# Gate and up projections of a routed feed-forward: weight columns as the stationary operand, 256 tokens as the moving one

## The chip, the cores and the metric

The kernel runs on one core of one Trainium2 chip. The metric is the device time of one launch in microseconds (us); three runs are shown. The engines are named as in the profile: PE (TensorE matmul), PEld (TensorE weight load), DVE (VectorE), ACT (ScalarE), POOL (GpSimd), SP (SyncE, which issues the loads).

## The reference

Two layers act on 16 sequences of 128 tokens with 512 features. The first is cross-attention (16 query heads, 4 key heads, head size 128) with a residual. The second picks 16 of every 128 tokens, 256 in all, by a router score, and runs one transformer block over them alone. The diff touches the last part of that block:

```python
S = B * k                                  # 256 selected tokens
h2 = _rms_norm(x1, ln2_w)                  # 256 x 512
mlp = jax.nn.silu(h2 @ w_gate) * (h2 @ w_up) @ w_down      # inner size 2048
processed = x1 + mlp
gated = gate * processed + (1.0 - gate) * x
output = hidden_states.at[b, idx].set(gated.reshape(B, k, D))
```

## The kernel before, in words

Each fp32 operand of a product is held as a rounded high part and a low part (the rest), both float32r. `product` makes three matmuls of them: high by high, high by low, low by high. Every matmul has its own weight load. `turn` is four 128 x 128 transposes on PE, from SBUF to a PSUM bank. After a `turn`, ACT copies the bank to the high part (line 938) and DVE subtracts to get the low part (`low`, line 1211).

The 256 tokens are two blocks j = 0, 1 of 128 rows. `hT_hi` and `hT_lo` hold the normed rows turned: features on the partitions, shape [128, j, 4 chunks of features, 128 tokens]. The inner size 2048 is worked in FI = 4 pieces m of W = 512 columns. For each m there are three weight pieces of 1 MB: gate, up and down. A piece is loaded by SP into one of three `raw` buffers; ACT copies it to `wp_hi` (`split_high`), DVE subtracts one half of `wp_lo` and POOL the other half (line 832), both called `split_low`. Four slots of `wp` rotate: a split waits until the piece four before it has been used up (`used_up`).

Before, for each m and j, `gate_rows` and `up_rows` make a row tile of 128 tokens by 512 columns: the turned tokens are stationary, 512 weight columns move, 12 matmuls each. ACT takes tanh of the gate bank (line 1196). DVE makes silu (line 1658) and multiplies by the up bank (line 1662) into `act_row` (the buffer `turned`). `turn_inner` turns that tile, ACT and DVE split it into `fqT_hi[:, j]` and `fqT_lo[:, j]`, and `down` multiplies by `w_down` and accumulates in the banks `f_W[j]` over all m (24 matmuls of 512 per m).

All order is written out by hand and each engine runs its own list in order. On PE: turn of h block 0, gate(0,0), turn of h block 1, up(0,0), gate(0,1), up(0,1); then for m = 0..3: gate(m+1, both j), turn_inner(m), up(m+1, both j), down(m). For the last piece the turns of m = 3 stand inside down(2), between j = 0 and j = 1. On ACT for each m: two tanh, the splits `split_mlp(m)` (the last of the three waits for gate(m+1) to end), then the two high copies; a high copy of (m, j) waits for down(m-1, j). On DVE for each m: silu, product, silu, product, the three low halves of the weights, then the two low parts of the activations; at m = 0 two gating operations (line 1676) follow. After the last down, DVE makes the final rows (line 1681) and POOL scatters them to the output.

Of the kernel before, what the change touches and what calls it, by code (L numbers as in the profile page):

```python
# [5 lines left out]
def xattn_then_routed_ffn(  # L6
# [48 lines left out]
    P = 128  # L55
    NB, S, D = x.shape
    DC = D // P
# [8 lines left out]
    NSEL = NB * PICK  # L66
    NJ = NSEL // P
# [8 lines left out]
    FI = w_gate.shape[1] // W  # L76
    NSLOT = 4
# [50 lines left out]
    def p_gate(m):  # L128
        return P_MLP if m == 0 else P_MLP + 3 * m - 1

    def p_up(m):
        return p_gate(m) + 1
# [12 lines left out]
    with ctx:  # L145
        def sem(name):
            return ctx.enter_context(nc.semaphore(name))

        def sb_in(stack, name, shape, dt=fp32):
            return stack.enter_context(nc.sbuf_tensor(name, shape, dt))  # L150

        def split_in(stack, name, shape):
            return (sb_in(stack, name + "_hi", shape, f32r), sb_in(stack, name + "_lo", shape, f32r))
# [93 lines left out]
        with ExitStack() as st:  # L247
            wp_hi = [sb_in(st, f"wp_hi{i}", [P, 4, W], f32r) for i in range(NSLOT)]
            wp_lo = [sb_in(st, f"wp_lo{i}", [P, 4, W], f32r) for i in range(NSLOT)]

            raw.append(sb_in(st, "raw2", [P, 4, W]))
            hT_hi, hT_lo = split_in(st, "hT", [P, NJ, DC, P])
            fkT_hi, fkT_lo = split_in(st, "fkT", [P, FKV, NSEL])
            fv_hi, fv_lo = split_in(st, "fv", [P, NJ, FKV * HD])
            fqT_hi, fqT_lo = split_in(st, "fqT", [P, NJ, QUAD, P])
# [31 lines left out]
        act_row = turned  # L287
# [15 lines left out]
        f_proj = [b_q, b_y]  # L303
        f_T, f_T2, f_S, f_O = b_qT, b_pT, b_s, b_o
        f_W = [b_xT, b_s2]
# [109 lines left out]
        hT_lo_done = sem("hT_lo_done")  # L415
# [28 lines left out]
        gated = sem("gated")  # L444
        upped = sem("upped")
        tanh_done = sem("tanh_done")
        silu_done = sem("silu_done")
        act_done = sem("act_done")
        act_turned = sem("act_turned")
        aT_hi_done = sem("aT_hi_done")  # L450
        aT_lo_done = sem("aT_lo_done")
        mlp_done = sem("mlp_done")
# [9 lines left out]
        def wait(eng, s, n):  # L462

            if not isinstance(n, int) or n > 0:
                eng.wait_ge(s, n)
# [22 lines left out]
        def split_mlp(m):  # L488
            return range(P_MLP + 4 + 3 * m, min(P_MLP + 4 + 3 * (m + 1), NP))
# [446 lines left out]
        def _(act):  # L936
            def copy(dst, src):
                return act.activation(dst, src, ACT.Copy)  # L938
# [138 lines left out]
            def split_high(n):  # L1077
                act.wait_ge(raw_loaded[RAW_OF[n]], 16 * NTH_RAW[n])
                if n >= NSLOT:

                    act.wait_ge(*used_up[n - NSLOT])
                copy(wp_hi[n % NSLOT][:], raw[RAW_OF[n]][:]).then_inc(piece_hi, 1)
# [108 lines left out]
            for m in range(FI):  # L1191
                for j in range(NJ):
                    act.wait_ge(gated, NJ * m + j + 1)

                    wait(act, act_done, NJ * (m - 1) + j + 1)
                    act.activation(tanh_row[j][:], f_proj[j][:], ACT.Tanh, scale=0.5).then_inc(tanh_done, 1)
                for piece in split_mlp(m):
                    split_high(piece)
                for j in range(NJ):
                    act.wait_ge(act_turned, NJ * m + j + 1)  # L1200

                    wait(act, mlp_done, NJ * (m - 1) + j + 1)
                    copy(fqT_hi[:, j].rearrange("p h t -> p (h t)"), (f_T, f_T2)[j][:]
                         ).then_inc(aT_hi_done, 1)


# [1 line left out]
        def _(dve):  # L1208
            def low(dst, src, hi):

                return dve.tensor_tensor(dst, src, hi.bitcast(fp32), ALU.subtract)  # L1211
# [370 lines left out]
            for n in range(FQ):  # L1582
# [20 lines left out]
                for i, (heads, col) in enumerate(SCORE_TILES):  # L1603
                    width = W // heads
                    bank = (f_S, f_T2, f_T)[i]
# [47 lines left out]
            for m in range(FI):  # L1653
                for j in range(NJ):
                    dve.wait_ge(tanh_done, NJ * m + j + 1)

                    wait(dve, act_turned, NJ * (m - 1) + j + 1)
                    dve.scalar_tensor_tensor(act_row[j][:], tanh_row[j][:], 1.0, f_proj[j][:],
                                             ALU.add, ALU.mult).then_inc(silu_done, 1)
                    dve.wait_ge(silu_done, NJ * m + j + 1)  # L1660
                    dve.wait_ge(upped, NJ * m + j + 1)
                    dve.scalar_tensor_tensor(act_row[j][:], act_row[j][:], 0.5, (f_S, f_O)[j][:],
                                             ALU.mult, ALU.mult).then_inc(act_done, 1)
                for piece in split_mlp(m):
                    split_low(piece)
                for j in range(NJ):
                    dve.wait_ge(aT_hi_done, NJ * m + j + 1)
                    low(fqT_lo[:, j].rearrange("p h t -> p (h t)"), (f_T, f_T2)[j][:],
                        fqT_hi[:, j].rearrange("p h t -> p (h t)")).then_inc(aT_lo_done, 1)
                if m == 0:  # L1670

                    dve.wait_ge(attn_copied, NJ)
                    dve.wait_ge(g_made, 2)
                    dve.wait_ge(gathered_base, 16 * NJ)
                    for j in range(NJ):
                        dve.scalar_tensor_tensor(attn_row[j][:], attn_row[j][:], gate[:, j:j + 1], base[j][:],
                                                 ALU.mult, ALU.add).then_inc(attn_gated, 1)
# [8 lines left out]
        def _(pe):  # L1686
            def product(dst, left, right, start, stop):

                pe.matmul(dst, left[0], right[0], start=start, stop=False)  # L1689
                pe.matmul(dst, left[0], right[1], start=False, stop=False)  # L1690
                return pe.matmul(dst, left[1], right[0], start=False, stop=stop)  # L1691

            def turn(dst, src, n=4):

                for i in range(n):
                    last = pe.transpose(dst[:, i * P:(i + 1) * P], src[:, i * P:(i + 1) * P], ident[:])
                return last
# [175 lines left out]
            def turn_h(i):  # L1873
                pe.wait_ge(hn_made, i + 1)
                turn((f_T, f_T2)[i % NJ], hn_row[i % NJ]).then_inc(h_turned, 1)
# [13 lines left out]
            def piece_rows(n, c):  # L1889
                return wp_hi[n % NSLOT][:, c, :], wp_lo[n % NSLOT][:, c, :]  # L1890

            def project(bank, j, n):

                for c in range(DC):
                    last = product(bank[:], (hT_hi[:, j, c, :], hT_lo[:, j, c, :]), piece_rows(n, c),
                                   c == 0, c == DC - 1)
                return last
# [146 lines left out]
            attend_out(FQ - 1)  # L2044


            def gate_rows(m, j):
                piece_ready(p_gate(m))
                if m == 0:
                    pe.wait_ge(hT_lo_done, NJ + j + 1)  # L2050
                wait(pe, silu_done, NJ * (m - 1) + j + 1)
                project(f_proj[j], j, p_gate(m)).then_inc(gated, 1)

            def up_rows(m, j):
                piece_ready(p_up(m))
                wait(pe, act_done, NJ * (m - 1) + j + 1)
                project((f_S, f_O)[j], j, p_up(m)).then_inc(upped, 1)

            def turn_inner(m):
                for j in range(NJ):  # L2060
                    pe.wait_ge(act_done, NJ * m + j + 1)

                    wait(pe, aT_lo_done, NJ * (m - 1) + j + 1)
                    turn((f_T, f_T2)[j], act_row[j]).then_inc(act_turned, 1)

            turn_h(NJ)
            gate_rows(0, 0)
            turn_h(NJ + 1)
            up_rows(0, 0)
            gate_rows(0, 1)  # L2070
            up_rows(0, 1)
            for m in range(FI):
                if m < FI - 1:
                    for j in range(NJ):
                        gate_rows(m + 1, j)
                    turn_inner(m)
                    for j in range(NJ):
                        up_rows(m + 1, j)
                piece_ready(p_down(m))
                if m == 0:  # L2080

                    pe.wait_ge(attn_copied, NJ)
                for j in range(NJ):
                    pe.wait_ge(aT_lo_done, NJ * m + j + 1)
                    for c in range(4):
                        last = product(f_W[j][:], (fqT_hi[:, j, c, :], fqT_lo[:, j, c, :]),
                                       piece_rows(p_down(m), c),
                                       m == 0 and c == 0, m == FI - 1 and c == 3)
                    last.then_inc(mlp_done, 1)
                    if m == FI - 2 and j == NJ - 2:  # L2090

                        turn_inner(FI - 1)


# [39 lines left out]
```

## Time and profile before

| | us |
|---|---|
| median of 3 runs (lowest, highest) | 909.02 (906.36, 913.1) |
| span of the profiled execution | 901.1 |
| what lies around the span (909.02 - 901.1) | 7.9 |
| PE busy in the span | 826.7 (92%) |
| DVE, ACT, POOL busy | 622.7, 474.8, 453.8 |

The span is read from the first to the last instruction of one execution. Times in the profile are counted from its start. The part that the diff touches lies from about 822 us to the end. In the rows, `b_q`, `b_y` are the gate banks, `b_scores`, `b_o` the up banks, `b_qT`, `b_pT` the banks of turns, and `b_xT` with the other half of `b_scores` the accumulators `f_W`.

### The profile page before, as it was taken

To read this page: it belongs to the slowest core of one execution; us is meant where nothing else is said; L and a number is where in the kernel's file an instruction comes from. 1 tells how busy PE (TensorE), PEld (TensorE's weight loads), DVE (VectorE), ACT (ScalarE), POOL (GpSimd) and SP (SyncE) were. 2 spreads that over 40 slices of the span, in tenths; PEclk is the share of its full clock that TensorE was granted. 3 is DMA by queue.
4 is the path that set the end of the run, shared out by engine and by line. 5 is a ranking of instruction groups with operands and counts; after the bars stand their busy time and mean duration, and the time that the engine had idled before them with its cause. 6 is when DMAs were issued, how large, how long until landed. Compare 5 with 4: busy or idle time off the path is not lost. (4 is left out here: it accounts for less than half of the span.)

```text
span 901.1 us, 14347 instructions
## 1 busy us (share of the span) xinstructions
PE 826.7 (92%) x4216; PEld 688.0 (76%) x4216; DVE 622.7 (69%) x1053; ACT 474.8 (53%) x1620; POOL 453.8 (50%) x501
## 2 busy tenths in 40 slices
PE   6999958999999999999999999999977677767997
PEld 5888747888888888888888888888755566656886
DVE  4454445777778777777777777777767988873932
ACT  4556435665565656655655665566552434443441
POOL 2333343555564565555565555565574664442660
PEclk9999989999999999999999999999998988999999
DMA  6656553111111111111112112110156342213520
GB/s 202 205 188 219 176 177 129 26 58 58 35 47 58 35 47 58 35 47 58 45 37 70 35 35 70 47 44 27 45 171 224 133 148 73 85 47 117 187 94 23
DMA packets 49288, 81.38 MB, mean 90 GB/s; under 512 B 4144, under 2 KB 12464, under 8 KB 49264
## 3 DMA queue, kind: packets, MB, share of 16 engines
q1 hardware_dynamic: 48688, 79.25, 26.9%
q0 software_dynamic: 576, 1.84, 0.6%
q8 instruction: 12, 0.20, 0.1%
q14 instruction: 12, 0.10, 0.0%
HBM read 63.77 MB, written 17.30 MB: 90 GB/s over the span
## 5 line engine op out<-in xcount | busy, mean ns | idle before, releaser
L1026 ACT ACTIVATE sq_junk<-q_row 128x128 bf16<-128x128 f32 x256 | 76.1, 298 | 157.6 <-DVE q_row L1280 157.6
L1034 ACT ACTIVATE p_row<-s_row,neg_max 128x128 f32<-128x128 f32 x256 | 99.8, 391 | 37.5 <-DVE neg_max L1301 37.5
L1689 PE MATMUL b_y<-wo_hi,oT_hi 128*128 128x512 f32 x256 | 106.8, 417 | 1.0 <-DVE oT_lo L1211 1.0
L1689 PE MATMUL b_q<-wq_hi,xT_hi 128*128 128x512 f32 x252 | 105.4, 418 | 2.2 <-DVE k_row L1234 2.2
L1690 PE MATMUL b_y<-wo_lo,oT_hi 128*128 128x512 f32 x256 | 101.0, 394 | 0.0
L1691 PE MATMUL b_y<-wo_hi,oT_lo 128*128 128x512 f32 x256 | 100.8, 394 | 0.0
L764 POOL TENSOR_TENSOR p_row<-p_row,p_inv 128x512 f32<-128x512 f32 x64 | 66.6, 1040 | 67.1 <-DVE p_inv L1310 67.1
L1691 PE MATMUL b_q<-wq_hi,xT_lo 128*128 128x512 f32 x252 | 99.6, 395 | 0.0
L1690 PE MATMUL b_q<-wq_lo,xT_hi 128*128 128x512 f32 x252 | 99.2, 393 | 0.0
L722 POOL TENSOR_TENSOR q_rs<-q_ss,eps_head 128x4 f32<-128x4 f32 x64 | 12.8, 199 | 151.4 <-ACT sq_junk L1026 151.4
L832 POOL TENSOR_TENSOR wp_lo<-raw,wp_hi 128x1024 fp32r<-128x1024 f32 x24 | 71.5, 2986 | 30.8 <-ACT wp_hi L938 30.8
L1280 DVE TENSOR_TENSOR q_row<-b_q,bq_row 128x512 f32<-128x512 f32 x63 | 43.6, 691 | 39.7 <-PE b_q L1691 39.6
L760 POOL TENSOR_TENSOR q_nrm<-q_row,q_rs 128x512 f32<-128x512 f32 x64 | 66.6, 1040 | 6.1 <-POOL q_rs L724 2.2
L1776 PE MATMUL b_scores<-kT,qT_hi 128*128 128x256 f32 x256 | 64.8, 285 | 4.9 <-DVE qT_lo L1285 4.8
L724 POOL TENSOR_TENSOR q_rs<-q_rs,half 128x4 f32<-128x4 f32 x64 | 64.9, 1013 | 5.0
L1777 PE MATMUL b_scores<-kT,qT_lo 128*128 128x256 f32 x256 | 64.8, 285 | 0.0
L938 ACT ACTIVATE wp_hi<-raw 128x2048 fp32r<-128x2048 f32 x24 | 45.9, 1914 | 30.4 <-PE b_y L1691 7.5
L1211 DVE TENSOR_TENSOR oT_lo<-b_o,oT_hi 128x512 fp32r<-128x512 f32 x64 | 43.7, 684 | 21.4 <-ACT oT_hi L938 20.0
L1291 DVE TENSOR_TENSOR s_row<-b_scores,mask 128x512 f32<-128x512 f32 x64 | 44.3, 692 | 19.4 <-PE b_scores L1777 19.4
L1691 PEld LDWEIGHTS b_y<-wo_hi,oT_lo 128*128 128x128 f32 x256 | 48.1, 188 | 11.8
L1776 PEld LDWEIGHTS b_scores<-kT,qT_hi 128*128 128x128 f32 x256 | 49.1, 192 | 9.7 <-DVE qT_lo L1285 6.2
L1691 PEld LDWEIGHTS b_q<-wq_hi,xT_lo 128*128 128x128 f32 x252 | 47.8, 190 | 11.2
(287 smaller groups left out, 2352.7 us busy)
## 6 DMA issues: line engine op xcount, KB each, us to landing
cx<-in_ctx_dram SPq DMA_DIRECT2D x16, 256.0 KB, 2.7
wq_raw<-in_L_xattn_Wq_dram SPq DMA_DIRECT2D x16, 256.0 KB, 2.7
wo_raw<-in_L_xattn_Wo_dram SPq DMA_DIRECT2D x16, 256.0 KB, 3.1
v_store<-v_out SPq DMA_DIRECT2D x16, 256.0 KB, 3.3
k_store<-k_out SPq DMA_DIRECT2D x16, 256.0 KB, 2.1
xr<-in_x_dram SPq DMA_DIRECT2D x16, 256.0 KB, 2.7
k_raw<-k_store SPq DMA_DIRECT2D x16, 256.0 KB, 2.6
v_raw<-v_store SPq DMA_DIRECT2D x16, 256.0 KB, 2.8
```

What stands on the lines that cost most here:

```text
L724: pool.tensor_tensor(dst, dst, half[:, 0:dst.shape[1]], ALU.pow).then_inc(rooted, 1)
L760: pool.tensor_tensor(q_nrm[:], q_row[:], per_head(q_rs, HD), ALU.mult).then_inc(q_normed, 1)
L764: pool.tensor_tensor(p_row[:], p_row[:], per_head(p_inv, S), ALU.mult).then_inc(p_normed, 1)
L832: pool.tensor_tensor(wp_lo[n % NSLOT][:, 0:2, :], raw[RAW_OF[n]][:, 0:2, :], wp_hi[n % NSLOT][:, 0:2, :].bitcast(fp32), ALU.subtract).then ...
L938: return act.activation(dst, src, ACT.Copy)
L1026: sq = act.activation(sq_junk[:, h, :], q_row[:, h, :], ACT.Square, accum_out=q_ss[:, h:h + 1])
L1034: e = act.activation(p_row[:, h, :], s_row[:, h, :], ACT.Exp, bias=neg_max[:, h:h + 1], accum_out=p_sum[:, h:h + 1])
L1689: pe.matmul(dst, left[0], right[0], start=start, stop=False)
L1690: pe.matmul(dst, left[0], right[1], start=False, stop=False)
L1691: return pe.matmul(dst, left[1], right[0], start=False, stop=stop)
L1776: pe.matmul(b_scores[:, h, :], qT_hi[:, hs], keys, start=True, stop=False)
L1777: last = pe.matmul(b_scores[:, h, :], qT_lo[:, hs], keys, start=False, stop=True)
```

## The change

Gate and up are made turned. For piece m and half g (256 of the 512 columns), `project_turned` takes 128 weight columns as the stationary operand and the 256 tokens of both blocks as the moving operand, twice over (a = 0, 1), into one bank: 128 columns of the inner size on the partitions, 256 tokens along. The moving operand is the two-part slice `hT_hi[:, :, c, :]`. The bank holds the same number of values as before. tanh, silu and the product run on it as before. `turn_inner` and its semaphore are gone: ACT copies the high part straight from `act_row`, which is in SBUF, and DVE's `low` reads `act_row` and `fqT_hi`, both in SBUF. A half g now feeds both token blocks of `down`. So each high copy waits for the whole of down(m-1), down waits for both low parts, PE waits for both turned blocks of h before its first gate, and the order on PE is turn, turn, gate(0,·), up(0,·), then for each m: gate(m+1,·), up(m+1,·), down(m).

```diff
-                for j in range(NJ):
-                    act.wait_ge(act_turned, NJ * m + j + 1)
-
-                    wait(act, mlp_done, NJ * (m - 1) + j + 1)
-                    copy(fqT_hi[:, j].rearrange("p h t -> p (h t)"), (f_T, f_T2)[j][:]
+                for g in range(2):
+                    act.wait_ge(act_done, 2 * m + g + 1)
+
+                    wait(act, mlp_done, NJ * m)
+                    copy(fqT_hi[:, g].rearrange("p h t -> p (h t)"), act_row[g][:]
                          ).then_inc(aT_hi_done, 1)
...
-                    wait(dve, act_turned, NJ * (m - 1) + j + 1)
+                    wait(dve, aT_lo_done, 2 * (m - 1) + j + 1)
...
-                    low(fqT_lo[:, j].rearrange("p h t -> p (h t)"), (f_T, f_T2)[j][:],
+                    low(fqT_lo[:, j].rearrange("p h t -> p (h t)"), act_row[j][:],
                         fqT_hi[:, j].rearrange("p h t -> p (h t)")).then_inc(aT_lo_done, 1)
...
+            def project_turned(bank, n, g):
+
+                for a in range(2):
+                    fs_ = slice((2 * g + a) * P, (2 * g + a + 1) * P)
+                    for c in range(DC):
+                        last = product(bank[:, a * NSEL:(a + 1) * NSEL].rearrange("p (j t) -> p j t", j=NJ),
+                                       (wp_hi[n % NSLOT][:, c, fs_], wp_lo[n % NSLOT][:, c, fs_]),
+                                       (hT_hi[:, :, c, :], hT_lo[:, :, c, :]), c == 0, c == DC - 1)
+                return last
+
+            def gate_columns(m, g):
                 piece_ready(p_gate(m))
-                if m == 0:
-                    pe.wait_ge(hT_lo_done, NJ + j + 1)
-                wait(pe, silu_done, NJ * (m - 1) + j + 1)
-                project(f_proj[j], j, p_gate(m)).then_inc(gated, 1)
+                wait(pe, silu_done, 2 * (m - 1) + g + 1)
+                project_turned(f_proj[g], p_gate(m), g).then_inc(gated, 1)
...
-            turn_h(NJ)
-            gate_rows(0, 0)
-            turn_h(NJ + 1)
-            up_rows(0, 0)
-            gate_rows(0, 1)
-            up_rows(0, 1)
+            for j in range(NJ):
+                turn_h(NJ + j)
+            pe.wait_ge(hT_lo_done, 2 * NJ)
+            project_inner(0)
             for m in range(FI):
                 if m < FI - 1:
-                    for j in range(NJ):
-                        gate_rows(m + 1, j)
-                    turn_inner(m)
-                    for j in range(NJ):
-                        up_rows(m + 1, j)
+                    project_inner(m + 1)
                 piece_ready(p_down(m))
...
+                pe.wait_ge(aT_lo_done, 2 * (m + 1))
                 for j in range(NJ):
-                    pe.wait_ge(aT_lo_done, NJ * m + j + 1)
                     for c in range(4):
-                        last = product(f_W[j][:], (fqT_hi[:, j, c, :], fqT_lo[:, j, c, :]),
+                        tile_ = 2 * (c % 2) + j
+                        last = product(f_W[j][:], (fqT_hi[:, c // 2, tile_, :], fqT_lo[:, c // 2, tile_, :]),
                                        piece_rows(p_down(m), c),
                                        m == 0 and c == 0, m == FI - 1 and c == 3)
                     last.then_inc(mlp_done, 1)
-                    if m == FI - 2 and j == NJ - 2:
-
-                        turn_inner(FI - 1)
```

## Rows read from the trace of the kernel before

**Rows 1.** The page, section 1: busy time, share of the span, instructions.

```profile
PE 826.7 (92%) x4216; PEld 688.0 (76%) x4216; DVE 622.7 (69%) x1053; ACT 474.8 (53%) x1620; POOL 453.8 (50%) x501
```

**Rows 2.** A window of 829 to 836 us; the waits of 820 to 902 us.

```profile
829.00:836.00 7.00, 7.00 (x34) 5.78 (x33) 3.39 (x3) 4.57 (x8) 2.66 (x1) 1.00 0.00 0
```

```profile
PE b_q L1689 <- DVE hT_lo L1211: 2.0, 1, 2.0
```

**Rows 3.** Timeline of PE around turn_inner(0): start us, us, engine, what.

```profile
843.13 0.40 PE L1691 MATMUL b_y<-wp_hi,hT_lo 128*128 128x512 f32 x1
843.37 0.60 PE L1696 MATMUL b_qT<-ident,turned 128*128 128x128 f32 x4
...
844.47 0.40 PE L1690 MATMUL b_scores<-wp_lo,hT_hi 128*128 128x512 f32 x1
```

**Rows 4.** Timeline of PE, first and last of 23 matmuls of 512 columns.

```profile
849.92 0.39 PE L1690 MATMUL b_xT<-wp_lo,fqT_hi 128*128 128x512 f32 x1
...
854.91 0.39 PE L1691 MATMUL b_scores<-wp_hi,fqT_lo 128*128 128x512 f32 x1
```

**Rows 5.** Timeline of PE: 8 matmuls of 256 columns; two of 128.

```profile
443.94 0.28 PE L1776 MATMUL b_scores<-kT,qT_hi 128*128 128x256 f32 x1
...
444.78 0.28 PE L1777 MATMUL b_scores<-kT,qT_lo 128*128 128x256 f32 x1
...
749.20 0.28 PE L1690 MATMUL b_scores<-fkT_lo,fqT_hi 128*128 128x128 f32 x1
749.31 0.28 PE L1691 MATMUL b_scores<-fkT_hi,fqT_lo 128*128 128x128 f32 x1
```

**Rows 6.** Timeline, 822 to 830 us: the start of the feed-forward.

```profile
822.95 0.75 DVE L1455 SCALAR_TENSOR_TENSOR hn_row<-x_row,f_rs,ln_row 128x512 f32<-128x512 f32 x1 [1.72 <-POOL f_rs L841]
...
823.75 0.66 PE L1696 MATMUL b_qT<-ident,hn_row 128*128 128x128 f32 x4 [0.54 <-DVE hn_row L1455]
...
825.57 0.69 DVE L1211 TENSOR_TENSOR hT_lo<-b_qT,hT_hi 128x512 fp32r<-128x512 f32 x1 [1.27 <-ACT hT_hi L938]
826.18 0.74 DVE L1455 SCALAR_TENSOR_TENSOR hn_row<-x_row,f_rs,ln_row 128x512 f32<-128x512 f32 x1
...
826.41 0.47 PE L1689 MATMUL b_q<-wp_hi,hT_hi 128*128 128x512 f32 x1 [2.00 <-DVE hT_lo L1211]
...
829.26 0.60 PE L1696 MATMUL b_pT<-ident,hn_row 128*128 128x128 f32 x4
...
829.89 0.60 ACT L938 ACTIVATE hT_hi<-b_pT 128x512 fp32r<-128x512 f32 x1 [4.35 <-PE b_pT L1696]
```

**Rows 7.** Timeline of ACT, POOL and DVE, 843 to 848 us.

```profile
843.62 1.92 ACT L938 ACTIVATE wp_hi<-raw 128x2048 fp32r<-128x2048 f32 x1 [3.54 <-PE b_y L1691]
...
845.62 3.44 POOL L832 TENSOR_TENSOR wp_lo<-raw,wp_hi 128x1024 fp32r<-128x1024 f32 x1 [2.01 <-ACT wp_hi L938]
...
846.72 0.68 DVE L1211 TENSOR_TENSOR fqT_lo<-b_qT,fqT_hi 128x512 fp32r<-128x512 f32 x1
847.32 0.68 DVE L1211 TENSOR_TENSOR fqT_lo<-b_pT,fqT_hi 128x512 fp32r<-128x512 f32 x1
847.91 1.70 DVE L1676 SCALAR_TENSOR_TENSOR h_sel<-h_sel,gate,by_cos 128x512 f32<-128x512 f32 x1
```

**Rows 8.** Timeline of the last turns and splits, 890 to 892 us.

```profile
890.23 0.39 PE L1691 MATMUL b_scores<-wp_hi,fqT_lo 128*128 128x512 f32 x1
...
890.72 0.60 ACT L938 ACTIVATE fqT_hi<-b_pT 128x512 fp32r<-128x512 f32 x1 [2.64 <-PE b_scores L1691]
...
891.35 0.69 DVE L1211 TENSOR_TENSOR fqT_lo<-b_pT,fqT_hi 128x512 fp32r<-128x512 f32 x1 [2.54 <-ACT fqT_hi L938]
```

**Rows 9.** PE's restarts after two pauses; a window (PE, PEld, DVE, ACT, POOL, clock).

```profile
667.72 0.47 PE L1689 MATMUL b_q<-wp_hi,hT_hi 128*128 128x512 f32 x1 [2.41 <-DVE hT_lo L1211]
...
690.98 0.50 PE L1689 MATMUL b_q<-wp_hi,hT_hi 128*128 128x512 f32 x1 [2.50 <-DVE hT_lo L1211]
```

```profile
692.50:695.50 3.00, 3.00 (x8) 2.34 (x7) 0.12 (x1) 0.06 (x1) 0.00 (x0) 0.50 1.05 206
```

More of the change, by code:

```diff
@@ L448, in xattn_then_routed_ffn @@
         act_done = sem("act_done")
-        act_turned = sem("act_turned")
         aT_hi_done = sem("aT_hi_done")
@@ L2044, in _ @@
             attend_out(FQ - 1)
-            def gate_rows(m, j):
-                piece_ready(p_gate(m))
-                if m == 0:
-                    pe.wait_ge(hT_lo_done, NJ + j + 1)
-                wait(pe, silu_done, NJ * (m - 1) + j + 1)
-                project(f_proj[j], j, p_gate(m)).then_inc(gated, 1)
-            def up_rows(m, j):
-                piece_ready(p_up(m))
-                wait(pe, act_done, NJ * (m - 1) + j + 1)
-                project((f_S, f_O)[j], j, p_up(m)).then_inc(upped, 1)
@@ L2059, in turn_inner @@
-            def turn_inner(m):
-                for j in range(NJ):
-                    pe.wait_ge(act_done, NJ * m + j + 1)
-                    wait(pe, aT_lo_done, NJ * (m - 1) + j + 1)
-                    turn((f_T, f_T2)[j], act_row[j]).then_inc(act_turned, 1)
-            turn_h(NJ)
-            gate_rows(0, 0)
-            turn_h(NJ + 1)
-            up_rows(0, 0)
-            gate_rows(0, 1)
-            up_rows(0, 1)
+            def project_turned(bank, n, g):
[6 more added lines that the diff above has]
+                return last
@@ new lines, in gate_columns, with up_columns, project_inner @@
+            def gate_columns(m, g):
+                piece_ready(p_gate(m))
+                wait(pe, silu_done, 2 * (m - 1) + g + 1)
+                project_turned(f_proj[g], p_gate(m), g).then_inc(gated, 1)
+            def up_columns(m, g):
+                piece_ready(p_up(m))
+                wait(pe, act_done, 2 * (m - 1) + g + 1)
+                project_turned((f_S, f_O)[g], p_up(m), g).then_inc(upped, 1)
+            def project_inner(m):
+                for g in range(2):
+                    gate_columns(m, g)
+                for g in range(2):
+                    up_columns(m, g)
@@ L2072, in _ @@
+            for j in range(NJ):
+                turn_h(NJ + j)
+            pe.wait_ge(hT_lo_done, 2 * NJ)
+            project_inner(0)
             for m in range(FI):
                 if m < FI - 1:
-                    for j in range(NJ):
-                        gate_rows(m + 1, j)
-                    turn_inner(m)
-                    for j in range(NJ):
-                        up_rows(m + 1, j)
+                    project_inner(m + 1)
                 piece_ready(p_down(m))
```

## The prediction

> **What bounds the kernel now.** I read the page first, then windows and waits of the last 80 us, then the timeline there. The page says that PE is busy for 92% of the span [rows 1]. The reader is to see in the window and the list of waits [rows 2] that from 826.4 us to the end PE never pauses: all 7.00 us of the window are busy at full granted clock, and from 820 us on the only wait of PE on another engine that exceeds 1 us is the 2.0 us for the first turned block of h. So the part that the change touches is one unbroken chain of matmuls, and everything else (tanh, silu, splits, loads) lies beside it. Two things can change its length: how long PE's own list takes, and whether a wait opens that is hidden today.
>
> **The change part by part.** The sum goes against the profiled execution (span 901.1 us; the median 909.02 has 7.9 us around it, which I leave as they are).
>
> *Turns removed.* Between the last gate matmul at 843.13 and the second up matmul at 844.47 lie 1.34 us [rows 3]; two matmuls of 512 columns take 0.45 of that, so eight transposes cost 0.88 us on the path. Four pieces: 4 x 0.88 = **-3.5 us**. The turn of h block 1 (four transposes, half of that) leaves the stream and goes into PE's idle time: **-0.4**.
>
> *Shape of gate and up.* Before, 4 pieces x 2 matrices x 2 blocks x 12 = 192 matmuls of 512 columns. From 849.92 to 854.91 there are 22 steps, 0.227 us each [rows 4]: 43.6 us. After, 384 matmuls of 256 columns. The trace has such matmuls with a fresh weight load each: 7 steps from 443.94 to 444.78, 0.120 us each [rows 5]. That makes 46.1 us, **+2.5**. Two halves cost 0.240 where one whole costs 0.227. The moving operand in two strips has no row; a strip of 128 columns is contiguous, so I take nothing for it. Bounds: 0.1135 (half a 512) gives 0.0, a step that is worse by 10% than the row gives +7.1.
>
> The Trainium skill (page "TensorE: Matmul & The Clock Gate", section "Back-to-back issue gap") gives a warm gap of N / 2.4 + 2.5 ns, 109 ns for 256 columns and 216 for 512. By that the halves would cost 384 x 0.109 - 192 x 0.216 = +0.4 us instead of +2.5, and the result would be 914.5. The rows show 120 and 227, both about 11 ns longer, and this fixed part is paid twice as often.
>
> *The start.* PE must now have both blocks of h turned and split. The row of block 1 is ready at 826.18 + 0.74 = 826.92. The same steps as in the rows follow [rows 6]: 0.05 to PE, 0.66 for the turn, 0.03 and 0.60 for ACT, 0.03 and 0.69 for DVE, 0.15 to PE. That is 829.13 instead of 826.41: **+2.7**. Today this chain runs beside gate(0,0), which began with block 0 alone.
>
> *The low parts of the activations.* Here a cover is lost. `low` used to read one operand from PSUM. At 846.72 and 847.32 such operations take 0.68 us although POOL is in its 3.44 us subtraction, 845.62 to 849.06. The next DVE operation has two inputs in SBUF: it takes 1.70 us and ends at 849.61, 0.55 after POOL has ended [rows 7]. I read that as DVE being held while POOL works. After the change `low` has both inputs in SBUF. Let S be the start of the last gate matmul of piece m+1. ACT's split starts at S + 0.37 (0.28 for the matmul, 0.09 to ACT), POOL 2.00 later, and ends at S + 5.81. The two lows end at S + 6.36 and, 0.60 later [rows 7], S + 6.96; PE could start down(m) at S + 7.11. But it is there at S + 0.12 + 48 x 0.120 = S + 5.88. The stall is 1.2 us, and a first matmul behind a wait costs 0.1 more. It falls at m = 0 and m = 1, where that split stands ahead of the low parts: 2 x 1.3 = **+2.6**. At m = 2 the split is released by down(1), a whole gate and up earlier, and at m = 3 there is none. Queued behind the held low on DVE are silu and product of piece m+1; they are wanted only after down(m), 5.4 us later, so nothing is late through them. Bounds: 0 if DVE isn't held (low ends at S + 4.1, before S + 5.88), 3.6 if POOL's end slips by half a microsecond.
>
> *The end.* The high copies of piece 3 now wait for all of down(2), with no PE work left between. Let X be the start of its last matmul. ACT starts at X + 0.49 (0.39, then 0.10) and takes 0.60, DVE's first low starts at X + 1.12 [rows 8], the second 0.60 later [rows 7], ends at X + 2.40, and PE starts at X + 2.55 where it would have at X + 0.23. With 0.1 for the restart: **+2.4**. Before, one copy lay under down(2, 1), the other under down(3, 0).
>
> *Other moves.* The loads on SP and the splits are released by the same counts of gate, up and down, in the same order; I cost them at nothing because the gate and up of one piece cover them (11.5 us against 5.4 for a split). Uncovered, a late load would cost its delay in full. tanh, silu and product keep shape and number.
>
> *The clock.* PE is without matmuls from 823.2 to 829.1, with two turns inside. A pause of 2.41 us and one of 2.50 us behind eight transposes [rows 9] were each followed, about 1 us after the restart, by a fall of the granted clock from 1.00 to 0.50, the level of 1.2 GHz; eight matmuls of 512 then took 3.0 us. The pause ahead of 826.41 did without one, but now it is nearly twice as long, so I count a fall. It lasts some 3.2 us, in which about 1.4 us of work at full clock is lost: **+1.4**, bounds 0 and 2.8 (no fall, two such stretches; the second an estimate from the same row).
>
> The sum: -3.5 - 0.4 + 2.5 + 2.7 + 2.6 + 2.4 + 1.4 = **+7.7**, a span of 908.8 and a time of 909.02 + 7.7 = 916.7, 0.8% above before. A measurement of this kernel can tell about 1% (9.1 us) from no change, so this is within it.
>
> **The rivals.** *A: the weight load sets the step.* Pairs of 128 columns run at 0.112 us a step [rows 5], though they stream half as many columns as those at 0.120: the load of 128 stationary columns alone seems to take 0.11. In the new stream loads come at that rate for 11.5 us on end, where today's longest such stretches are some ten matmuls. If load and two-strip read get in each other's way and the step is 0.130, this adds 3.8: 920.5, slower than before. It decides from a step of 0.124 on, where the sum passes 9.1. For it: there is little slack between 0.112 and 0.120. Against: all 256-wide stretches that I looked at have 0.120. *B: DVE isn't held* by POOL for this operation: 7.7 - 2.6 = +5.1, 914.1. For it: the held operation in the row has a third, scalar operand, the new one has not. Against: the weight halves on DVE, which are the same instruction as the new low, are also drawn out when POOL is busy. *C: the clock holds*: +6.3, 915.3. *D: the change gains on PE as the removal of turns suggests*: step 0.1135, no hold, no fall, only start and end as computed: -3.9 + 0.0 + 2.7 + 2.4 = +1.2, 910.2.
>
> **How the numbers follow.** The forecast has a chance of 0.50, A 0.15, B 0.12, C 0.15, D 0.08. The predicted time is the forecast's, 916.7. The range runs from 911 to 921: it takes in B, C and A at 0.130, leaves out D and the far end of A. Chances: slower by over 1% (above 918.1) is A and a quarter of the forecast, for bounds of its terms and for the spread of the runs: 0.27. Faster by over 1% would need all terms but the turns to vanish and more: 0.01. Within 1%: 0.72.
>
> **What would show it.** In the profile after: the first gate matmul near 829.1 and a clock of 0.50 within some microseconds of it; steps of 0.120 in the 256-wide stream; fqT_lo of pieces 0 and 1 longer than 1 us, ending about 0.55 after POOL's wp_lo, with a wait of PE of about 1.2 us on DVE ahead of down(0) and down(1); none ahead of down(2); one of 2.1 to 2.4 us ahead of down(3), with ACT and DVE in turn inside it. The prediction is wrong if the step differs from 0.120 by more than 0.004, if the lows of pieces 0 and 1 take 0.68 us beside POOL, or if a load of a weight piece shows up as PE's releaser.

## The result, and the profile after

| | before | after |
|---|---|---|
| median of the runs, us (lowest, highest) | 908.17 (903.99, 913.1) | 916.08 (912.33, 920.24) |
| runs | 11 | 11 |
| profiled execution: span, mean granted clock | 901.1, 0.975 | 911.5, 0.967 |

The ratio is 1.0091, with a 95% interval of 1.0067 to 1.0114: the change costs 0.9%, where 0.8% and 916.7 us were forecast. The profiled execution of before is a quick one: 901.1 us, where the 26 executions measured beside e9 have spans of 900.9 to 911.3 and a median of 907.9.

Section 1 of the page of after, to set beside [rows 1]:

```profile
PE 830.7 (91%) x4376; PEld 698.6 (77%) x4376; DVE 626.0 (69%) x1053; ACT 475.0 (52%) x1620; POOL 453.0 (50%) x501
```

The count fits the change: 192 matmuls of 512 columns became 384 of 256, and the eight turns of the product, 32 transposes, went, so 4216 + 192 - 32 = 4376. PE is busy only 4.0 us longer while the span grew by 10.4: most of the loss is time in which PE does nothing, and part of it is not in this stage at all. To keep these apart I compare one stretch in every kernel: from the start of DVE's `hn_row` for the first block of the last norm (before: 822.95, [rows 6]; after: 825.03) to the start of the last matmul (before 895.67, after 906.01). It is 72.72 us before and **80.98 us after, 8.26 longer** (the sum predicted 7.7). The other 2.08 us lie ahead of it, in code that is the same in both; experiments 9 and 10 come back to them.

The timeline of after on PE and DVE at the start of the stretch:

```profile
825.03 0.75 DVE L1454 SCALAR_TENSOR_TENSOR hn_row<-x_row,f_rs,ln_row 128x512 f32<-128x512 f32 x1 [1.72 <-POOL f_rs L840]
...
829.06 1.11 PE L1695 MATMUL b_pT<-ident,hn_row 128*128 128x128 f32 x4 [2.57 <-DVE hn_row L1454]
...
831.58 0.58 PE L1688 MATMUL b_q<-hT_hi,wp_hi 128*128 128x256 f32 x1 [1.41 <-DVE hT_lo L1210]
...
834.74 0.42 PE L1690 MATMUL b_q<-hT_hi,wp_lo 128*128 128x256 f32 x1
...
835.12 0.28 PE L1689 MATMUL b_q<-hT_lo,wp_hi 128*128 128x256 f32 x1
...
837.99 0.28 PE L1689 MATMUL b_y<-hT_lo,wp_hi 128*128 128x256 f32 x1
```

Windows of after (us, then busy time of PE, PEld, DVE, ACT, POOL with counts, granted clock, DMA share, GB/s):

```profile
826.00:828.00 2.00, 0.49 (x4) 0.25 (x3) 0.73 (x2) 1.21 (x3) 0.69 (x2) 1.00 0.48 184
828.00:830.00 2.00, 0.94 (x4) 0.71 (x4) 1.00 (x2) 0.00 (x0) 0.04 (x1) 0.56 0.00 0
829.00:831.50 2.50, 1.11 (x4) 0.71 (x4) 0.67 (x2) 1.29 (x3) 0.00 (x0) 0.50 0.00 0
831.60:834.90 3.30, 3.30 (x15) 3.30 (x16) 1.29 (x2) 2.07 (x3) 1.25 (x1) 0.50 0.00 0
835.00:838.00 3.00, 3.00 (x27) 3.00 (x27) 2.86 (x3) 0.60 (x1) 2.09 (x1) 0.99 0.00 0
```

The reader is to see three things. The first gate matmul starts 6.55 us after `hn_row`; in [rows 6] it is 826.41 - 822.95 = 3.46. The clock is 1.00 to 828 us and falls in PE's pause behind the first turn. It is at 0.50, the level of 1.2 GHz, while the second block is turned, so that turn takes 1.11 us instead of the 0.66 of [rows 6], and it stays there until 834.95. From then on PE runs without a gap: 24 steps from 835.12 to 837.99 are 0.120 us each, the price of [rows 5], with the moving operand in two strips.

The lows of piece 0 and PE's first `down`, in the timeline of after:

```profile
852.68 1.23 DVE L1210 TENSOR_TENSOR wp_lo<-raw,wp_hi 128x1024 fp32r<-128x1024 f32 x1 [4.53 <-ACT wp_hi L937]
852.73 3.44 POOL L831 TENSOR_TENSOR wp_lo<-raw,wp_hi 128x1024 fp32r<-128x1024 f32 x1 [2.32 <-ACT wp_hi L937]
853.82 3.50 DVE L1210 TENSOR_TENSOR fqT_lo<-turned,fqT_hi 128x512 fp32r<-128x512 f32 x2
...
856.11 0.28 PE L1690 MATMUL b_o<-hT_hi,wp_lo 128*128 128x256 f32 x1
857.47 0.47 PE L1688 MATMUL b_xT<-wp_hi,fqT_hi 128*128 128x512 f32 x1 [1.07 <-DVE fqT_lo L1210]
```

Two lows that took 0.68 us each and followed one another at 0.60 [rows 7] now take 3.50 together, and they end at 857.32, after POOL's 856.17. PE steps 1.36 us where 0.12 would do: 1.24 lost here, and the same at down(1), 1.36 us from 874.42 to 875.78. At down(2) nothing is lost: 892.73 to 892.85. Then comes the end:

```profile
898.09 0.39 PE L1690 MATMUL b_scores<-wp_hi,fqT_lo 128*128 128x512 f32 x1
898.58 1.15 ACT L937 ACTIVATE fqT_hi<-turned 128x512 fp32r<-128x512 f32 x2 [10.69 <-PE b_scores L1690]
899.24 1.29 DVE L1210 TENSOR_TENSOR fqT_lo<-turned,fqT_hi 128x512 fp32r<-128x512 f32 x2 [5.43 <-ACT fqT_hi L937]
900.68 0.47 PE L1688 MATMUL b_xT<-wp_hi,fqT_hi 128*128 128x512 f32 x1 [2.20 <-DVE fqT_lo L1210]
```

2.59 us from one matmul to the next where a step is 0.23: 2.36 lost, the chain of ACT and DVE in full view. The list of waits of after has these three as one group (total, times, longest):

```profile
PE b_xT L1688 <- DVE fqT_lo L1210: 4.3, 3, 2.2
```

### The profile page after: what moved, and what is told of

The parts are those of the page before. It is cut to its first block and busy times, and to the rows that moved or that the text cites. A ratio compares the mean times of both kernels' runs of the same rounds, so it can differ in the third digit from the quotient of the medians.

```text
span 911.5 us, 14661 instructions
## 1 busy us (share of the span) xinstructions
PE 830.7 (91%) x4376; PEld 698.6 (77%) x4376; DVE 626.0 (69%) x1053; ACT 475.0 (52%) x1620; POOL 453.0 (50%) x501
```

## The experiments

The terms of the sum were tested one by one, then together. The last pair asks what the pauses of PE ahead of the stretch cost. Kernels e3 to e7 start from the changed kernel, e1, e2 and e9 from the one before. e8 and e10 mix both; e2 leaves the turns out, so its output is not the reference's. All stretches and rows are of the one profiled execution of each, all ratios are to the kernel before on the same chip. A ratio next to 1 whose interval holds 1 tells no change.

| | stretch, us (expected) | time, us | ratio (95% interval) |
|---|---|---|---|
| before | 72.72 | 909.2 to 909.6 | |
| after | 80.98 | 916.08 | 1.0091 (1.0067 to 1.0114) |
| e1 both turns ahead | 76.37 (76.4) | 910.32 | 1.0027 (1.0000 to 1.0055) |
| e2 no turns | 71.27 (71.2) | 904.46 | 0.9970 (0.9941 to 0.9998) |
| e3 product in PSUM | 78.55 (78.4) | 915.07 | 1.0070 (1.0047 to 1.0093) |
| e4 spare buffer | 78.44 (78.6) | 913.41 | 1.0043 (1.0019 to 1.0068) |
| e5 order | 78.27 (78.4) | 916.48 | 1.0094 (1.0059 to 1.0128) |
| e6 pauses filled | 80.55 (79.1 to 79.6) | 914.56 | 1.0055 (1.0029 to 1.0081) |
| e7 e4, e5, e6 at once | 73.87 (74.4) | 908.97 | 0.9999 (0.9976 to 1.0022) |
| e8 hybrid | 71.98 (71.9) | 907.28 | 0.9985 (0.9958 to 1.0012) |
| e9 before, pauses filled | 72.72 | 901.17 | 0.9915 (0.9884 to 0.9946) |
| e10 hybrid, pauses filled | 71.97 | 899.15 | 0.9898 (0.9862 to 0.9935) |

**e1: the start alone.** The kernel before, with both turns of h and a wait for both ahead of the first gate.

```diff
             turn_h(NJ)
-            gate_rows(0, 0)
             turn_h(NJ + 1)
+            pe.wait_ge(hT_lo_done, 2 * NJ)
+            gate_rows(0, 0)
             up_rows(0, 0)
```

> The kernel before, with one part of the change: both blocks of h are turned and waited for ahead of the first gate. Call the stretch the time from the start of DVE's first hn_row of the last norm to the start of the last matmul: 72.7 us in the kernel before, 81.0 in the changed one. My theory (the start costs 2.7, gives back 0.4 for the turn moved, and brings a fall of the clock worth 1.4): stretch 76.4, first gate matmul about 2.7 later after hn_row than before, 0.50 clock in the first microseconds of gate. Rival (the clock falls or not by chance, whatever the pause): 75.0. Rival (the start is hidden, since up and gate are waiting for nothing): 72.7.

The stretch grew by 3.65 us. The timeline of e1 shows the first gate matmul 6.10 us after `hn_row` at 822.80, 2.64 later than before, and the clock at 0.50 from there to about 832:

```profile
826.83 0.66 PE L1696 MATMUL b_pT<-ident,hn_row 128*128 128x128 f32 x4 [2.57 <-DVE hn_row L1455]
...
828.90 0.79 PE L1689 MATMUL b_q<-wp_hi,hT_hi 128*128 128x512 f32 x1 [1.41 <-DVE hT_lo L1211]
```

Windows of e1:

```profile
828.00:828.50 0.50, 0.00 (x0) 0.00 (x0) 0.34 (x1) 0.50 (x3) 0.00 (x0) 1.00 0.00 0
828.50:829.00 0.50, 0.10 (x1) 0.10 (x1) 0.35 (x1) 0.50 (x3) 0.00 (x0) 0.76 0.00 0
```

Here the turn of block 1 still took 0.66: the clock fell between it and the gate. In after it fell ahead of the turn, which explains why after's start is 0.45 us longer still. So the fall came in both forms of gate and up. The profiles of e3, e4 and e5, which have the same start as after, show it too, each with a turn of 1.11 us; those of before, e2 and e8, where gate(0,0) follows the first turn, don't. The start is worth 2.6 to 3.1 us plus the half clock.

**e2: the turns alone.** The kernel before without `turn_inner`; the splits read `act_row` in SBUF, and `down` gets the product unturned.

```diff
-                    act.wait_ge(act_turned, NJ * m + j + 1)
+                    act.wait_ge(act_done, NJ * m + j + 1)
...
-                    copy(fqT_hi[:, j].rearrange("p h t -> p (h t)"), (f_T, f_T2)[j][:]
+                    copy(fqT_hi[:, j].rearrange("p h t -> p (h t)"), act_row[j][:]
...
-                    low(fqT_lo[:, j].rearrange("p h t -> p (h t)"), (f_T, f_T2)[j][:],
+                    low(fqT_lo[:, j].rearrange("p h t -> p (h t)"), act_row[j][:],
...
-                    turn_inner(m)
...
```

> The kernel before, with turn_inner left out: the high copies and the low parts read act_row in SBUF, so down gets the product unturned (the output is not the reference's). Rows of 512 columns, start and order are as before. Removing the turns alone gives -3.5. Theory of the held low: at m = 0 and 1 the first low ends about 0.55 us after POOL's wp_lo, and PE waits some 0.9 to 1.1 us ahead of down, so the stretch is 72.7 - 3.5 + 2.0 = 71.2; the last copies wait as before for one half of down(2) and down(3, 0) covers the other, plus 0 to 0.5. Rival (a low from SBUF is not held): fqT_lo stays at 0.68 us, no wait, stretch 69.2.

The stretch is only 1.45 us shorter, where the turns alone would give 3.5. The timeline of e2 says where the rest went:

```profile
848.49 3.49 DVE L1210 TENSOR_TENSOR fqT_lo<-turned,fqT_hi 128x512 fp32r<-128x512 f32 x2
...
851.53 0.47 PE L1688 MATMUL b_xT<-wp_hi,fqT_hi 128*128 128x512 f32 x1 [0.79 <-DVE fqT_lo L1210]
```

PE waits 0.79 us ahead of down(0), and as long ahead of down(1). The lows are held for 3.49 us in the row form too, as soon as both of their inputs are in SBUF. It is not the shape of gate and up that does it.

**e3: the product in PSUM.** The changed kernel, with DVE's product written to the two idle banks of the turns, from where ACT and `low` read it.

```diff
-                    dve.scalar_tensor_tensor(act_row[j][:], act_row[j][:], 0.5, (f_S, f_O)[j][:],
+                    dve.scalar_tensor_tensor((f_T, f_T2)[j][:], act_row[j][:], 0.5, (f_S, f_O)[j][:],
...
-                    low(fqT_lo[:, j].rearrange("p h t -> p (h t)"), act_row[j][:],
+                    low(fqT_lo[:, j].rearrange("p h t -> p (h t)"), (f_T, f_T2)[j][:],
```

> The changed kernel, with DVE writing the product of silu and up into the two idle turn banks in PSUM, from which ACT copies and DVE's low reads. Theory (low is held by POOL because both its inputs are in SBUF): fqT_lo back to 0.68 us each, no PE wait ahead of down(0) and down(1), stretch 81.0 - 2.6 = 78.4. Rival (low is late because it queues behind the weight halves on DVE, wherever it reads): waits stay at 1.07, stretch 81.0. Rival (the time for writing to PSUM adds to DVE): product op longer than 0.69.

In the timeline of e3, POOL is in the same 3.44 us instruction, and the low beside it is short:

```profile
857.17 3.44 POOL L831 TENSOR_TENSOR wp_lo<-raw,wp_hi 128x1024 fp32r<-128x1024 f32 x1 [2.32 <-ACT wp_hi L937]
...
858.27 0.68 DVE L1210 TENSOR_TENSOR fqT_lo<-b_qT,fqT_hi 128x512 fp32r<-128x512 f32 x1
```

Of the three waits ahead of `down` only the 2.2 us at the end stays. One operand of `low` moved from SBUF to PSUM takes out 2.43 us of the stretch: this is the cause of the waits at down(0) and down(1). (The first 24 gate matmuls, most of them at half clock, took 4.77 us in e3 and 4.49 in after. Without this 0.28 it would be 2.71; the two waits of after add up to 2.64.)

**e4: a spare buffer for the odd pieces.** The parts of pieces 1 and 3 go into `foT_hi` and `foT_lo`, which are free here, so a high copy waits for the down before the last one.

```diff
-                    wait(act, mlp_done, NJ * m)
-                    copy(fqT_hi[:, g].rearrange("p h t -> p (h t)"), act_row[g][:]
+                    wait(act, mlp_done, NJ * (m - 1))
+                    copy(inner(m, 0, g), act_row[g][:]
```

> The changed kernel, with the activations of pieces 1 and 3 split into the idle buffer foT, so that the high copies wait for down(m-2) and not down(m-1). Theory: the 2.2 us wait ahead of down(3) goes, the rest stays: stretch 81.0 - 2.4 = 78.6. Rival (the last low is held or late for another reason, such as the product of piece 3): a wait of over 0.5 us ahead of down(3) stays.

The wait of 2.2 us ahead of down(3) is gone and the other two stand; the stretch is 2.54 us shorter.

**e5: another order on ACT and DVE.** The two high copies and the two lows stand ahead of the last of the three weight splits.

```diff
-                for piece in split_mlp(m):
+                pieces = list(split_mlp(m))
+                for piece in pieces[:-1]:
                     split_high(piece)
...
+                for piece in pieces[-1:]:
+                    split_high(piece)
```

> The changed kernel, with the high copies and low parts of piece m put ahead of the last of the three weight splits on ACT and DVE, so that they are made while gate(m+1) runs. Theory of the held low: still long beside POOL, but done before PE comes to down(0) and down(1); the two waits of 1.07 us go, stretch 81.0 - 2.6 = 78.4, and the wait of 2.2 us ahead of down(3) stays. Rival (PE waits for something else there, the weight piece of down): the waits stay, stretch 81.0.

The lows are held as long as ever, but sooner, and no wait stands at down(0) or down(1). From the timeline of e5:

```profile
848.94 3.49 DVE L1213 TENSOR_TENSOR fqT_lo<-turned,fqT_hi 128x512 fp32r<-128x512 f32 x2
```

The stretch is 2.71 us shorter. The whole time doesn't show it: 916.48 over 4 runs, with an interval (1.0059 to 1.0128) that holds both after's ratio and one 2.7 us less. These four runs had a mean granted clock of 0.960, the lowest of all kernels, against 0.965 in the eleven of after; what that goes with is told under "What is not settled". What is shown for e5 is shown in the profile alone.

**e6: the pauses of the start filled.** Ten matmuls of 512 columns behind the first turn of h and six behind the second, into a bank that nobody reads.

```diff
+            piece_ready(p_gate(0))
             for j in range(NJ):
                 turn_h(NJ + j)
+                for i in range((10, 6)[j]):
+                    pe.matmul(f_S[:], wp_hi[p_gate(0) % NSLOT][:, 0, 0:P], wp_hi[p_gate(0) % NSLOT][:, 0, :],
+                              start=True, stop=True)
```

> The changed kernel, with 10 and 6 matmuls of 512 columns without use put into PE's two pauses behind the turns of h, into the idle up bank. They take 2.3 and 1.4 us of pauses of 2.6 and 1.4 us. Theory (the clock falls because PE does nearly nothing for 6 us): no 0.50 in or behind the pauses, the first gate matmuls 0.120 apart, the turns at full rate: stretch 81.0 - 1.4 to 1.9 (0.4 of it for the second turn and its chain) = 79.1 to 79.6. Rival (the fall comes by itself, whatever PE does): 81.0 or up to 0.3 more.

The expectation held at the start and failed as a whole. Windows of e6, of the first gate and of down(3):

```profile
838.00:841.00 3.00, 2.98 (x25) 2.88 (x25) 0.92 (x2) 2.21 (x3) 0.81 (x1) 1.00 0.00 0
907.00:908.00 1.00, 1.00 (x4) 0.81 (x3) 0.00 (x0) 0.00 (x0) 0.00 (x0) 0.50 0.00 0
```

The first gate matmul came 6.11 us after `hn_row`, not 6.55, and the first 24 matmuls took 2.98 us, not 4.49: 1.95 us won. But this time the clock fell behind the wait ahead of the last down:

```profile
905.65 0.47 PE L1688 MATMUL b_xT<-wp_hi,fqT_hi 128*128 128x512 f32 x1 [2.20 <-DVE fqT_lo L1210]
...
912.56 0.39 PE L1690 MATMUL b_scores<-wp_hi,fqT_lo 128*128 128x512 f32 x1
```

The starts of its first and last matmul are 6.91 us apart; in after, 900.68 to 906.01, they are 5.33: 1.58 lost again. Neither theory had this. The wait of 2.2 us is there in the profiles of after, e3, e5 and e6, and a fall came behind it in e6 alone (the last down takes 5.32 to 5.34 us in the others).

**e7: e4, e5 and e6 at once.**

> The changed kernel with the spare buffer, the new order and the filled pauses together. If the three costs are separate: stretch 81.0 - 2.4 - 2.6 - 1.6 = 74.4, still 1.7 above the kernel before, which is the start (+2.3) and the 256-wide step (+2.5) less the turns (-3.5) and 0.4 for restarts. Rival (the costs hide each other): 73 or less. Whole time within 0.5% of before.

7.11 us less than after, where the effects add up to 2.54 + 2.71 + 1.95 = 7.20. The end wait is gone, and this profile has no fall in the last down: from 829 us to the end the clock is 1.00. What is left over before is 1.15 us of stretch: the later start (2.65) and the narrower steps (2.5) against the turns (3.9). The whole time is that of before (0.9999).

**e8: the hybrid.** Piece 0 by rows as before, with its turns, so that gate(0,0) can again begin with block 0; pieces 1 to 3 turned, with the spare buffer, and with the order of e5 for them.

```diff
             turn_h(NJ)
             gate_rows(0, 0)
             turn_h(NJ + 1)
             up_rows(0, 0)
             gate_rows(0, 1)
             up_rows(0, 1)
...
+                    for g in range(2):
+                        gate_columns(m + 1, g)
+                    if m == 0:
+                        turn_inner(0)
+                    for g in range(2):
+                        up_columns(m + 1, g)
```

> Piece 0 by rows and with turns as before (so gate(0,0) starts on block 0 alone), pieces 1 to 3 turned, with the spare buffer and the new order. Each turned piece gives 48 x 0.227 + 0.88 - 96 x 0.120 = 0.25 us back: stretch 72.7 - 0.8 = 71.9, provided that no wait opens. Whole time: not to be told from before. Rival (a wait opens where row and turned pieces meet): over 72.7.

The stretch is 0.74 us shorter than before's: what three turned pieces are worth when all their waits are mended. The whole time can't be told from before.

**e9: the kernel before, with its pauses filled.** Nine groups of 7 to 17 matmuls that nobody reads stand in PE's pauses between 664 and 826 us. One of them:

```diff
+            def idle_work(bank, left, right, count):
+                for i in range(count):
+                    pe.matmul(bank[:], left, right, start=True, stop=True)
...
+                        if n in (1, 2):
+                            r = TILES.index((PROJECTIONS.index(("q", n + 1)), 1))
+                            pe.wait_ge(f_biased, r + 1)
+                            idle_work(f_proj[(r + 1) % 2], hT_hi[:, 0, 0, :], fv_hi[:, 0, 0:W], 17)
```

> The kernel before, with matmuls without use put into nine pauses of PE of 2.4 to 4.9 us between the first projections of the second layer and its feed-forward, each filled to about three quarters. In the profile of before, eight falls of the clock lie there, worth 1.4 to 2.7 us each. Theory (the falls come from the pauses): no or hardly any 0.50 between 664 and 830 us, mean clock 0.99 or more, time 909 - 8 to 14 = 895 to 901. Rival (the stage is bound by DVE, so a slow PE costs little): clock up, time within 3 us of before. Rival (fillers delay real work): slower.

901.17 us, ratio 0.9915 (0.9884 to 0.9946): faster than before, by 8.4 us, and just above the 895 to 901 us that were expected. One group in the timeline of e9, and the same windows of before and of e9:

```profile
753.29 4.04 PE L1901 MATMUL b_q<-fv_hi,hT_hi 128*128 128x512 f32 x17
758.40 0.39 PE L1689 MATMUL b_qT<-fkT_hi,fqT_hi 128*128 128x256 f32 x1 [1.07 <-DVE foT_lo L1211]
```

```profile
720.00:760.00 40.00, 29.24 (x136) 24.61 (x137) 36.44 (x43) 16.59 (x39) 20.55 (x12) 0.84 0.35 111
800.00:826.00 26.00, 17.41 (x80) 13.62 (x78) 16.34 (x23) 12.04 (x28) 13.94 (x11) 0.93 0.27 95
```

```profile
720.00:760.00 40.00, 33.37 (x172) 27.39 (x172) 36.44 (x41) 16.67 (x31) 21.96 (x13) 0.96 0.29 94
800.00:826.00 26.00, 21.80 (x104) 17.07 (x104) 17.40 (x24) 12.04 (x28) 13.97 (x11) 1.00 0.30 101
```

The granted clock rises from 0.84 to 0.96 and from 0.93 to 1.00. Between 640 and 830 us before has nine stretches at half clock, 34.0 us in all, and e9 three, 10.2 us: more than the "no or hardly any" of the expectation, and a mean clock of 0.985 over the eight runs where 0.99 was expected.

**e10: the hybrid with the same fillers.**

> The hybrid with the same nine fillers. Theory: the gains add, 0.8 us under the filled kernel before, 894 to 900. Rival: no gain over it that can be told.

899.15 us, ratio 0.9898 (0.9862 to 0.9935). It beats both kernels. Over e9 it is 0.75 us shorter in the stretch, as e8 was over before; the whole times of e9 and e10 can't be told apart, as the rival had it.

## Why the prediction was right

The result fell within its range, and for the reasons given. The time alone would not show that: rival C's 915.3 us lies within the spread of the measurement too. The profile tells them apart. The terms, as the profile of after measures them in the stretch:

| term | predicted | measured |
|---|---|---|
| turns of the product, turn of h block 1 | -3.5, -0.4 | not seen singly; e2 agrees with -3.5 |
| 384 steps of 256 | +2.5 | 0.120 a step: +2.5 |
| start | +2.7 | 6.55 - 3.46 = +3.1 |
| held lows | 2 x 1.3 | 2 x (1.24 + 0.08) = +2.6 |
| end | +2.4 | 2.36 + 0.08 = +2.4 |
| clock | +1.4 | 4.49 - 2.98 = +1.5 |
| sum | +7.7 | +8.3, from unrounded terms (stretch: +8.26) |

(0.08 is what the first matmul behind a wait has over the common step: 857.47 to 857.77, 0.30, against 0.227. In the clock's row, 4.49 us are the first 24 gate matmuls of after and 2.98 those of e6, where the clock held.)

**What bounds the kernel** was read rightly. Each thing that came between matmuls of the stretch showed in full in its length, and nothing else did: no load became PE's releaser, and no wait of PE in the stretch is put down to tanh, silu or the product.

**The start** was the one term that was mis-sized, by 0.4 us. The prediction took the turn of block 1 at 0.66; it took 1.11. The step that failed is the fall "about 1 us after the restart", ahead of which the turn was costed at full clock. The order of events was another: the clock fell within the pause, ahead of the second turn in after and behind it in e1. The cost in the gate came out as predicted all the same (+1.5 for +1.4), and there some luck is in it: how much of the half clock falls on the gate depends on when it begins. In e3 it was 0.28 us more than in after.

**The held lows** came as computed, wait for wait, with none at down(2). Rival B is out: e2 shows the hold in the old form, e3 takes it away with one operand in PSUM, e5 leaves the hold and takes away the wait by coming sooner. The hold is then not the length of a DVE instruction but that of POOL's: two lows with both inputs in SBUF take 3.50 us and end 1.15 us after POOL. It works the other way too. Alone POOL's half takes 2.41 us; beside a DVE half that started 0.05 us earlier it takes 3.44, 1.03 longer, most of DVE's 1.23. The row of the first stands last in this piece of the timeline of after:

```profile
833.65 3.43 POOL L831 TENSOR_TENSOR wp_lo<-raw,wp_hi 128x1024 fp32r<-128x1024 f32 x1 [5.61 <-ACT wp_hi L937]
...
834.75 2.36 DVE L1649 TENSOR_SCALAR g_one<-g_exp 128x2 f32<-128x2 f32 x1
...
841.62 2.41 POOL L831 TENSOR_TENSOR wp_lo<-raw,wp_hi 128x1024 fp32r<-128x1024 f32 x1 [4.54 <-ACT wp_hi L937]
```

The Trainium skill (page "SBUF — State Buffer", section "Who interferes with whom") says that a DVE instruction with two SBUF inputs contends with a GpSimd instruction that reads SBUF, and that one with at most one SBUF input does not, outside DVE's two-port modes. It also says that the order of issue decides which of the two is blocked. The rows agree in both directions: 3.50 us against twice 0.68, and 3.44 against 2.41.

One thing more stands in these rows. The addition into `g_one`, of only 128 x 2 numbers and with one input in SBUF, lasts 2.36 us and ends at 837.11, 0.03 after POOL's instruction at 833.65. The profiles of before and of e1 have the same, 2.37 and 2.36 us. So one input in SBUF is no sure protection. It has no row without POOL beside it, so the hold is read from its end alone, and it delayed nothing here.

**The end** was right to a few hundredths. e4 shows that it was a matter of the buffer, not of the turned form: one more buffer gives 2.54 us back.

**The steps.** 0.120 over the whole of gate and up: rival A (a weight load that sets the step) and rival D (half a 512) are out. Two strips in the moving operand cost nothing that shows. (The side estimate of 914.5 in the prediction adds up to 914.6, and the measured step speaks against it: the halves cost +2.5, not +0.4.)

**The clock.** Rival C (no fall) is out: five profiles with this start (after, e1, e3, e4, e5) have the fall, and the two in which the pauses were filled (e6, e7) don't. What the prediction left out is that the new wait of 2.2 us at the end can bring a fall as well. In after it did not, in e6 it did, for 1.58 us. So the clock's term is not the single +1.4 but lies between 1.5 and some 3 us (1.5 + 1.58). Of four profiles with that wait one has the fall behind it, which says little of how often it comes.

**What is not settled.** The 2.08 us ahead of the stretch. From the profiled executions of before, after and e1 to e8, all with the same instructions up to there, the first `hn_row` starts anywhere between 822.80 (e1) and 832.01 us (e6). The time at half clock between 640 us and that `hn_row` goes with it:

| at half clock, us | first `hn_row`, us |
|---|---|
| 34 | 822.80 (e1), 822.95 (before) |
| 41 | 824.71 (e2), 825.03 (after), 826.97 (e8) |
| 44 | 825.96 (e5), 829.10 (e4) |
| 48 | 828.81 (e7), 829.20 (e3) |
| 51 | 832.01 (e6) |

A line through the ten points rises by 0.5 us for each us at half clock (correlation 0.94). So the 2.08 us between before and after go with some 7 us more at half clock in code that is the same; why one execution has more of it than another stays open. The whole runs show the same: over the 26 runs of before beside e9, the span falls by 6.0 us for 0.01 more of mean granted clock (correlation -0.78), and by 4.8 us over the eleven of after (-0.80). Taken at such rates, e5's clock of 0.960 for 0.965 would be worth 2 to 3 us, an estimate. So a single span says little of a change of 1%; the medians (7.9 us apart) and the stretch (8.3) agree with each other.

Of e9's gain of 8.4 us, the filled section (from the second layer's `hn_row` of block 1 to the last norm) has a part: it took 131.65 us in e9, and from 135.93 (before) to 139.38 (e4) in the ten profiles without fillers there, so 4.3 to 7.7 us less. The rest can't be placed from one profile of each.

## What to carry to other kernels

Taking work off the bounding engine pays only as far as it leaves the covers standing. Here 3.9 us of transposes were taken out of PE's stream, and with them went an early start on half the data, the time under which the last split ran, and the operand that kept DVE out of POOL's way, 8.1 us in all without the clock, and narrower matmuls cost another 2.5. Before an operand is moved from PSUM to SBUF, look at what POOL does beside the instruction; before two buffers' halves are merged into one wait, look for the last iteration, where nothing is left to hide behind. And where PE has pauses of some microseconds, read the granted clock of the stretches behind them: matmuls that nobody reads were worth more here (0.85%) than the change with all its waits mended (e8: 0.15%, which can't be told from nothing).

## What the runs showed of the hardware

- The granted clock can fall to 0.50 within a pause of PE (2.57 us ahead of a turn in after), not only behind it; the same pause with the same instructions ahead of it brought the fall in one execution (after) ahead of the turn and in another (e1) behind it.
- A single wait of 2.20 us in an unbroken stream of matmuls was followed by a fall in e6 (down(3) 6.91 us) and by none in after, e3 and e5 (5.33, 5.32 and 5.34 us).
- 109 matmuls that nobody reads could stand in pauses of PE and bring a gain: the section from the second layer's norm to the last one took 131.65 us, where ten profiles without them have 135.93 to 139.38.
- Executions of identical code put the same instruction up to 9.2 us apart, by about 0.5 us for each us that they had spent at half clock.
- Two DVE subtractions of 128x512 with both inputs in SBUF took 3.50 us beside a POOL subtraction that began before them, and twice 0.68 with one input in PSUM (e3); POOL's took 3.44 us instead of 2.41 where a DVE subtraction of 1.23 us had begun 0.05 earlier.
